# A recurrent layer with its r products on GpSimd, sums ahead of g, a root by Ln and Exp, products by element and no loop over pairs

**Profile.** How to read it: one execution, slowest core, us unless ns; L and a number is a source line. 1 busy time by engine, 2 the same in 40 slices (tenths; PEclk the granted TensorE clock), 3 DMA queues, 4 the chain that set the end, 5 groups by cost and what they waited for, 6 DMA issues and landing times.

```text
span 865.3 us, 12814 instructions
## 1 busy us (share of the span) xinstructions
PE 687.4 (79%) x4530; PEld 487.4 (56%) x4530; DVE 553.6 (64%) x1122; ACT 341.5 (39%) x940; POOL 138.6 (16%) x136
## 2 busy tenths in 40 slices
PE   5297687778998677788898678788899678887786
PEld 4133365556465555667465556566466466665665
DVE  3194367986358658997458657897439747824563
ACT  2004537445432137364442136454523147641111
POOL 5000032310201005220111005320111004402000
PEclk9659988999699889899799888989789899998998
DMA  2691034000000015000000015000000000000000
GB/s 74 144 351 36 1 96 92 2 4 3 1 1 8 27 47 127 2 4 3 1 1 8 27 47 128 1 4 3 0 1 8 1 13 1 2 1 1 0 1 12
DMA packets 15776, 27.80 MB, mean 32 GB/s; under 512 B 2892, under 2 KB 13692, under 8 KB 14332
## 3 DMA queue, kind: packets, MB, share of 16 engines
q1 hardware_dynamic: 11360, 16.80, 8.1%
q10 hardware_dynamic: 3648, 9.55, 3.1%
q0 software_dynamic: 704, 0.59, 0.3%
HBM read 21.41 MB, written 5.51 MB: 31 GB/s over the span
## 4 chain that ended last, share of the span: by engine, by line
PE 49%; DVE 23%; issue 16%; ACT 5%; POOL 4%; DMA 2%; ACTq 0%; DVEq 0%; SPq 0%; POOLq 0%
PE PB L1229 7%; PE PB L1215 5%; DVE MX L740 4%; PE PA L1171 4%; PE PB L1333 3%; PE PB L1402 3%; PE PA L1157 3%; PE PB L1391 3%; PE PB L1295 2%; PE PB L1353 2%; PE PB L1266 2%; POOL AREA_C L471 2%; PE PB L1303 2%; DVE XI L994 2%; PE PA L1131 1%
## 5 line engine op out<-in xcount | busy, mean ns | idle before, releaser
L740 DVE TENSOR_REDUCE MX<-PA 128x2 f32<-128x512 f32 x128 | 80.6, 677 | 20.7 <-PE PA L1131 20.5
L554 ACT ACTIVATE AREA_A<-PA 128x512 f32<-128x512 f32 x128 | 70.9, 594 | 51.5 <-PE PA L1157 50.5
L1058 PE MATMUL PA<-ident 128*128 128x256 bf16 x463 | 69.3, 293 | 22.9 <-issue 11.8
L1131 PE MATMUL PA<-KS,QS 96*128 96x256 bf16 x256 | 51.5, 317 | 21.5 <-DMA QS<-q_parts 15.6
L1058 PEld LDWEIGHTS PA<-ident 128*128 128x128 bf16 x463 | 46.5, 105 | 38.3 <-issue 21.8
L1157 PE MATMUL PA<-QS,KS 128*128 128x256 bf16 x256 | 50.0, 305 | 12.4 <-ACT AREA_A L554 9.8
L596 ACT ACTIVATE AREA_B<-AREA_B,NMX 128x128 f32<-128x128 f32 x128 | 49.4, 390 | 13.3 <-DVE NMX L872 13.2
L596 ACT ACTIVATE AREA_C<-AREA_C,NMX 128x128 f32<-128x128 f32 x128 | 49.5, 389 | 3.2 <-DVE NMX L872 2.3
L482 POOL TENSOR_TENSOR AREA_B<-AREA_B,LNT 128x512 f32<-128x512 f32 x16 | 20.1, 1266 | 184.2 <-DVE AREA_B L945 183.7
L1131 PEld LDWEIGHTS PA<-KS,QS 96*128 96x128 bf16 x256 | 22.4, 105 | 42.3 <-DVE MX L740 21.2
L1157 PEld LDWEIGHTS PA<-QS,KS 128*128 128x128 bf16 x256 | 20.1, 103 | 44.7 <-ACT AREA_A L554 31.2
(11 more groups left out here) (262 smaller groups left out, 1526.2 us busy)
## 6 DMA issues: line engine op xcount, KB each, us to landing
KS<-k_parts SPq DMA_DIRECT2D x12, 384.0 KB
QS<-q_parts SPq DMA_DIRECT2D x24, 192.0 KB
k_parts<-AREA_A SPq DMA_DIRECT2D x20, 128.0 KB, 2.4
W<-in_w_ff_dram ACTq DMA_DIRECT2D x2, 1024.0 KB, 11.7
W<-in_w_dram ACTq DMA_DIRECT2D x1, 2048.0 KB, 17.1
q_parts<-AREA_A SPq DMA_DIRECT2D x24, 64.0 KB, 2.1
WH<-in_wh_dram ACTq DMA_DIRECT2D x1, 1536.0 KB, 6.7
CTX<-in_ctxt_dram SPq DMA_DIRECT2D x4, 256.0 KB, 2.8
```

What stands on the lines that cost most here:

```text
L554: nc.scalar.activation(PT[:, u % (2 * G), :, :], PA[:, u % 2, :], ACT.Exp).then_inc(t_exp, 1)
L740: v.tensor_reduce(MX[:, b, :, h], PA[:, u % 3, :].rearrange("p (q k) -> p q k", q=2), AX.X, ALU.max).then_inc(s_max, 1)
L1058: nc.tensor.matmul(to, pattern[:, 0:128], pattern, start=True, stop=True)
L1131: last = mm(PA[:, u % 3, q * N:(q + 1) * N], QS[0:K_SCORES, b, h, q * 128:(q + 1) * 128], KS[0:K_SCORES, h, b * N:(b + 1) * N], start=True ...
```

**Starting point.**

| what | value |
|---|---|
| median of three runs | 864.68 us (859.77 to 864.91) |
| the profiled execution's own time | 866.99 us |
| its span | 865.3 us |
| TensorE matmul / VectorE / ScalarE / GpSimd busy | 687.4 / 553.6 / 341.5 / 138.6 us |
| mean granted clock of TensorE | 0.897 of full speed |
| the chain that ended last | TensorE 49%, VectorE 23%, issue 16%, ScalarE 5%, GpSimd 4% |

**Task.**

```python
xa = _ln(x, ln1_w, ln1_b)
...                                   # w, r, k, v, g from five mixes of xa and its shift
def step(s, rkvw):
    r_t, k_t, v_t, w_t = rkvw
    a = k_t[..., :, None] * v_t[..., None, :]
    out = jnp.einsum('bhi,bhij->bhj', r_t, u * a + s)
    s = a + w_t[..., :, None] * s
    return (s, out)
_, out = jax.lax.scan(step, s0, rkvw)
og = jnp.moveaxis(out, 0, 1).reshape(b, l, h, s_)      # 32 heads of 8
m = og.mean(-1, keepdims=True)
va = ((og - m) ** 2).mean(-1, keepdims=True)
og = ((og - m) / jnp.sqrt(va + 1e-05)).reshape(b, l, e) * gn_w + gn_b
x1 = x + og * g @ Wo.T
xc = _ln(x1, ln2_w, ln2_b)
...                                   # sx2: xc's shift
rr = jax.nn.sigmoid(xr2 @ Wfr.T)
kk = jnp.square(jax.nn.relu(xk2 @ Wfk.T))
return x1 + rr * (kk @ Wfv.T)
```

**Change tried.**

- Of the four r products of a pair (128x1024 elements each) GpSimd does three, behind the scans; VectorE keeps the last. The scans of a half now follow its own k*v product instead of both.
- The sums of the first half of the channels, and the bonus term's, run on TensorE ahead of the product for g, those of the second half behind it (phase `sum1`).
- The group norm's Sqrt on ScalarE and the reciprocal on VectorE become Ln and Exp with scale -0.5 on ScalarE; a small Ln on one column stands ahead of them.
- The products ff2, Wo and Wfv write each batch element to a PSUM bank of its own with its own signal, and VectorE's next steps go by element. The input of the product with Wfk is signalled ahead of that of Wfr.
- The loop of three trips is written out, and its register arithmetic with it.
- `AMONG` and `WARM` have new numbers. `WARM` adds up, by its table, to 145 filling matmuls a trip before and 179 after; for the first pair's stage A to 123 and 125, for the last pair's stage B to 247 and 256.

```diff
         PHASES_B += [("spread", e, half) for e in range(2) for half in range(2)]
-        PHASES_B += ["g3", "sum", "bonus", "centre", "gvar", "og", "wo"] + layer_ln(4) + ["xk", "fr", "fv"]
+        PHASES_B += ["sum", "g3", "sum1", "bonus", "centre", "gvar", "og", "wo"] + layer_ln(4) + ["xk", "fr", "fv"]
...
-                 (3, ('max', 2, 1)), (2, ('query', 1)), (2, ('score', 3, 0)), (1, ('max', 3, 0)), (2, ('score', 3, 1)),
-                 (1, ('exp', 3, 0)), (2, ('turn', 3, 1)), (1, ('sums', 3)), (1, ('turn', 3, 3)), (2, ('ctx', 3, 0)),
+                 (4, ('max', 2, 1)), (1, ('move', 2)), (1, ('exp', 2, 2)), (1, ('score', 3, 0)), (1, ('max', 3, 0)),
+                 (3, ('exp', 3, 0)), (2, ('turn', 3, 1)), (1, ('sums', 3)), (1, ('turn', 3, 3)), (2, ('ctx', 3, 0)),
                  (1, ('ln', 2)), (3, ('hat', 2)), (3, ('ff', 0)), (1, ('ff', 2)), (3, ('ff', 3)), (1, ('ln', 3)),
-                 (4, ('hat', 3)), (3, 'tx'), (1, ('mix', 0)), (1, ('mix', 1)), (3, ('mix', 2)), (1, ('mix', 3)),
-                 (2, ('mix', 4)), (3, 'v3'), (1, 'td2'), (1, 'r3'), (2, 'ruk'), (4, ('spread', 0, 1)),
-                 (4, ('spread', 1, 0)), (9, ('spread', 1, 1)), (1, 'bonus'), (1, 'centre'), (2, 'og'), (1, 'wo'))
+                 (4, ('hat', 3)), (3, 'tx'), (1, ('mix', 0)), (2, ('mix', 1)), (2, ('mix', 2)), (1, ('mix', 3)),
+                 (4, ('mix', 4)), (2, 'td1'), (1, 'v3'), (2, 'k3'), (2, 'ruk'), (2, ('spread', 0, 1)),
+                 (4, ('spread', 1, 0)), (3, ('spread', 1, 1)), (1, 'sum'), (2, 'g3'), (4, 'bonus'), (1, 'centre'),
+                 (2, 'og'), (1, 'wo'))
...
             walk(A=stage_a(eng, 0))
-            with eng.Fori(1, TRIPS) as it:
+            for it in range(1, TRIPS):
                 walk(A=stage_a(eng, it), B=stage_b(eng, it - 1))
             walk(B=stage_b(eng, TRIPS - 1))
...
+            for k in range(3):
+                e, half = k // 2, k % 2
+                yield ("spread", e, half)
+                js = slice(4 * half, 4 * half + 4)
+                pool.wait_ge(st_ready, due(st_ready, it, k + 1))
+                nc.gpsimd.tensor_tensor(ST3[:, e, js, :], ST3[:, e, js, :], R3[:, e, :].unsqueeze(1).to_broadcast([P, 4, T]),
+                                        ALU.mult).then_inc(y3_ready, 1)
...
+            nc.scalar.activation(cell_act[:, :], eps[:, :], ACT.Ln)
             act.wait_ge(cen_mm, due(cen_mm, it, 1))
             act.wait_ge(g3_ready, due(g3_ready, it, 1))
             nc.scalar.activation(Q3[:, :, :], PB[:, 2, :], ACT.Square).then_inc(cen_sq, 1)
             yield "gvar"
             act.wait_ge(gvar_mm, due(gvar_mm, it, 1))
-            nc.scalar.activation(XI[:, :, :], PB[:, 3, :], ACT.Sqrt, bias=eps[:, :]).then_inc(gsd_ready, 1)
+            link(act, "act_b", it, nc.scalar.activation(XI[:, :, :], PB[:, 3, :], ACT.Ln, bias=eps[:, :]))
+            nc.scalar.activation(XI[:, :, :], XI[:, :, :], ACT.Exp, scale=-0.5).then_inc(grsd_ready, 1)
...
-            def ln(i, src, names, meanwhile=None):
+            def ln(i, src, names, meanwhile=None, late=None):
                 yield ("ln", i)
-                for b in range(PAIR):
-                    last = v.bn_stats(BST[:, b, :], src[:, b, :])
-                step(last)
+                step(late(1) if late else [v.bn_stats(BST[:, b, :], src[:, b, :]) for b in range(PAIR)][-1])
...
+            def fed(b):
+                dve.wait_ge(ff2_mm, due(ff2_mm, it, b + 1))
+                v.tensor_tensor(X3[:, b, :], X3[:, b, :], PB[:, b, 0:N], ALU.add).then_inc(x4_ready, 1)
+                dve.wait_ge(x4_ready, due(x4_ready, it, b + 1))
+                return v.bn_stats(BST[:, b, :], X3[:, b, :])
...
+            def mixed(b):
+                dve.wait_ge(wo_mm, due(wo_mm, it, b + 1))
+
+                step(v.scalar_tensor_tensor(out=X3[:, b, :], in0=PB[:, b, 0:N], scalar=0.5, in1=X3[:, b, :], op0=ALU.mult,
+                                            op1=ALU.add))
+                return v.bn_stats(BST[:, b, :], X3[:, b, :])
...
+                if e:
+                    dve.wait_ge(st_ready, due(st_ready, it, 2))
...
-                dve.wait_ge(kv_ready, due(kv_ready, it, 2 * e + 2))
-                for js in (range(4), range(4, D3)):
-                    for j in js:
+                    dve.wait_ge(kv_ready, due(kv_ready, it, 2 * e + half + 1))
+                    for j in range(4 * half, 4 * half + 4):
                         last = v.tensor_tensor_scan(ST3[:, e, j, :], WS[:, e, :, :].rearrange("p b t -> p (b t)"),
                                                     KV3[:, j, :, :].rearrange("p b t -> p (b t)"), 0.0, ALU.mult, ALU.add)
-                    step(last)
-                    v.tensor_tensor(ST3[:, e, js[0]:js[0] + 4, :], ST3[:, e, js[0]:js[0] + 4, :],
-                                    R3[:, e, :].unsqueeze(1).to_broadcast([P, 4, T]), ALU.mult).then_inc(y3_ready, 1)
+                    if (e, half) != (1, 1):
+                        last.then_inc(st_ready, 1)
+                    else:
+                        step(last)
+                        v.tensor_tensor(ST3[:, e, js, :], ST3[:, e, js, :], R3[:, e, :].unsqueeze(1).to_broadcast([P, 4, T]),
+                                        ALU.mult).then_inc(y3_last, 1)
...
-            dve.wait_ge(gsd_ready, due(gsd_ready, it, 1))
-            step(v.reciprocal(XI[:, :, :], XI[:, :, :]))
+            dve.wait_ge(grsd_ready, due(grsd_ready, it, 1))
             step(v.tensor_tensor(RUK[:, :, :], RUK[:, :, :], XI[:, :, :], ALU.mult))
...
-                v.scalar_tensor_tensor(out=XI[:, e, :], in0=SX[:, e, :], scalar=cv("mk", e), in1=LNT[:, e, :],
-                                       op0=ALU.mult, op1=ALU.add)
+                last = v.scalar_tensor_tensor(out=XI[:, e, :], in0=SX[:, e, :], scalar=cv("mk", e), in1=LNT[:, e, :],
+                                              op0=ALU.mult, op1=ALU.add)
+            last.then_inc(xk_ready, 1)
+            for e in range(2):
                 last = v.scalar_tensor_tensor(out=XR[:, e, :], in0=SX[:, e, :], scalar=cv("mr", e), in1=LNT[:, e, :],
                                               op0=ALU.mult, op1=ALU.add)
-            last.then_inc(xk_ready, 1)
+            last.then_inc(xr_ready, 1)
...
+            for b in range(PAIR):
+                dve.wait_ge(fv_mm, due(fv_mm, it, b + 1))
+
+                step(v.scalar_tensor_tensor(out=FR[:, b, :], in0=FR[:, b, :], scalar=1.0, in1=PB[:, 2 + b, 0:N], op0=ALU.add,
+                                            op1=ALU.mult))
+                v.scalar_tensor_tensor(out=FR[:, b, :], in0=FR[:, b, :], scalar=0.5, in1=X3[:, b, :], op0=ALU.mult,
+                                       op1=ALU.add).then_inc(yo_ready, 1)
...
+            def project_by_element(bank, w, src, done, n=2):
+
+                for b in range(PAIR):
+                    for c in range(n):
+                        last = mm(PB[:, bank + b, 0:N], src(c, b), w(c), start=(c == 0), stop=(c == n - 1))
+                    last.then_inc(done, 1)
...
+            yield "sum"
+            pe.wait_ge(ruk_ready, due(ruk_ready, it, 1))
+            pe.wait_ge(kv_ready, due(kv_ready, it, 3))
+            for c in range(2):
+                mm(PB[:, 1, c * T:(c + 1) * T], SEL[:, 0, :], RUK[:, c, :], start=True, stop=True)
+            for j in range(D3):
+                if j % 4 == 0:
+                    pe.wait_ge(y3_ready, due(y3_ready, it, j // 4 + 1))
+                mm(PB[:, 0, 0:T], GATHER[:, D3 - 1 - j:D3 - 1 - j + P], ST3[:, 0, j, :], start=(j == 0), stop=(j == D3 - 1))
             yield "g3"
             pe.wait_ge(kv_ready, due(kv_ready, it, 4))
             project(3, lambda c, e: W3[:, c, 3, e * P:(e + 1) * P], lambda c: XMX[4][:, c, :]).then_inc(g3_mm, 1)
+            yield "sum1"
+            for j in range(D3):
+                if j == 0:
+                    pe.wait_ge(y3_ready, due(y3_ready, it, 3))
+                if j == 4:
+                    pe.wait_ge(y3_last, due(y3_last, it, 1))
+                last = mm(PB[:, 0, T:2 * T], GATHER[:, D3 - 1 - j:D3 - 1 - j + P], ST3[:, 1, j, :],
+                          start=(j == 0), stop=(j == D3 - 1))
             last.then_inc(bonus_mm, 1)
...
-            project_rows(0, lambda c: W3[:, c, 4, :], lambda c, b: XI[:, c, b * C:(b + 1) * C]).then_inc(wo_mm, 1)
+            project_by_element(0, lambda c: W3[:, c, 4, :], lambda c, b: XI[:, c, b * C:(b + 1) * C], wo_mm)
...
```

More of the change, by code:

```diff
@@ L185, in four_layers @@
         SDV = sb("SDV", [P, PAIR])
+        cell_act = sb("cell_act", [P, 1])
         VEP = sb("VEP", [P, PAIR])
@@ L267, in four_layers @@
         sp_mm, kv_ready = sem("sp_mm", 4), sem("kv_ready", 4)
-        y3_ready, ruk_ready = sem("y3_ready", 4), sem("ruk_ready")
+        st_ready, y3_ready, y3_last, ruk_ready = sem("st_ready", 3), sem("y3_ready", 3), sem("y3_last"), sem("ruk_ready")
         bonus_mm, o3_ready = sem("bonus_mm"), sem("o3_ready")
[L270 to L274, removed]
```

(87 more changed lines are left out.)

14 lines of the change are left out of this document (7 added, 7 removed), and 20 rows, old and new, of the table WARM.

**After the run.** Faster: a run takes 3.9% less time than it did.

The changed kernel took 828.0 us (median of four runs, 827.0 to 833.4) beside 864.8 us for the kernel before, a ratio of 0.961 with a 95% interval of 0.957 to 0.966. Measured once more in a later session it took 830.4 us beside 858.7, a ratio of 0.970 (0.965 to 0.974). The gain is thus 28 to 37 us. Of the kernel before with the loop written out, the first profiled execution (860.7 us) was disturbed, while its other four took 845.2 to 847.7 us, so nothing is concluded from the clock in its trace.

The account below looks back on a forecast made before the run. TensorE was taken to bound a trip up to the end of the sums, then the norm chain; stage B alone the last part. Gains of 7.9 us there and 7.2 in each of three trips made 29, taken as 25: 840 us, range 827 to 853.

Parts of the forecast that it names:

- the written-out loop: At each trip's turn: writing out the loop saves the branch, perhaps 0.3 us a trip; the table load behind it stays.
- the root: In the group norm: the 3.36 us reciprocal gives way to an Exp of about 0.7 us and a link, 2.6 us less a pair.
- the r products: Three of four leave VectorE, 1.23 us each; last scan ends about 3.7 us earlier: 3 us in last part, 0.5 a trip.
- the new order of the sums: Behind the spreads: the first half of the sums, 3.6 us, runs ahead of g and hides under scans.
- the products by element: VectorE starts on half of a 0.69 us step early; with ff2, wo, fv and earlier xk about 2.3 us a pair.
- The new merge: In the trips: puts work of stage A (next pair) behind the sums of stage B (current pair), 1.5 us a trip.
- The rival: TensorE, full in trips, pays for merge and 34 more filling matmuls, about 4 us a trip: about 870 us; no own chance.

**Why the prediction was right in direction and range, and which of its terms were mis-sized.**

The prediction was 840 us, 25 us below, and 828.0 us was measured (28 us below in the second measure). The direction held; the sum came out near by terms that were wrong in both directions, so its nearness is luck. In us over the whole kernel, forecast and then shown: the written-out loop 0.9, then 10 to 12; the root 10.4, then 5.9; the r products 4.5, then 1.4 in the stretch that holds them; the new order of the two stages 4.5 behind the sums, then nothing there and 7.9 ahead of them, which largely made up for what the new order of the sums would have lost; the products by element 9.2, then 3.7 behind the root.

**The main cause of the gain, its largest single part, is the loop written out.** The prediction gave a turn 0.3 us, the branch. In the trace of the kernel before, a turn holds up VectorE for 3.0 us and TensorE for 5.9 us with no releaser in the profile, and TensorE then restarts at half clock, so that the next first normalisation step begins 8.1 us after the end of a trip and not 2.5. Three trips have two turns, 11.3 us by these rows. With the loop alone written out, the kernel took 10.1 us less (847.3 beside 857.4) and 11.6 us less in a second measure (849.8 beside 861.4), 27 to 41% of the gain. The row that would have told it was in the trace before: VectorE's first step of a trip with 3.04 us of idle time "from issue". The prediction read only the end of the third trip, where no turn follows and the next step came at once.

**The root was sized at 2.6 us a pair and gave 1.5.** The prediction replaced the reciprocal of 3.36 us by an Exp of 0.7 us and a link. The group norm's part fell from 8.64 to 7.18 us in each of four pairs, 5.9 us and not 10.4. The missing piece is a table load of 1.28 us between Ln and Exp. The Sqrt's own load had run beside a matmul of 1.12 us before, so that it cost next to nothing. The Trainium skill's page "ScalarE: Activation LUTs", section "Table sets: the hidden batching unit", has Ln and then Exp in one set with one load; this trace differs, a load of 1283 ns stands ahead of the Exp in all four pairs, and the measurement decides.

**The products by element were sized at 2.3 us a pair.** From the root to the last step 0.6 to 0.9 us went in a trip, and 3.2 us in the last part. Of those 3.2, 1.8 are TensorE's clock and not the steps: in the profiled execution of the kernel before, the product with Wo took 3.78 us at a granted clock of 0.50; with the loop alone written out and the same steps it took 1.99 us at 1.00, and the part fell from 19.4 to 17.7 us. So the steps gave 1.5. ff2's share lies in a stretch whose length the clock sets, and could not be told apart.

**The r products on GpSimd were sized at 3 us in the last part and 0.5 in a trip.** The stretch from the bonus product to the end of the sums grew by 1.1 us in the last part and shrank by 0.8 in a trip. The step that failed is that the last scan would end 3.7 us earlier, the scans running on at 0.66 us each. A scan that meets GpSimd's product takes up to 1.85 us, so the three products moved in a pair, 3.7 us, cost 3.0 us of scans (12.1 us over four pairs), and in the last part the last scan ended 0.8 us earlier (20.03 us behind the start of the bonus product and not 20.85). The loss there is TensorE's: it waited 3.04 us for a k*v product, its clock fell to 0.50, 16 matmul instructions of the sums took 5.67 us and not 3.6, and the 24 filling matmuls and g came behind them. With ff2 for both elements at once and all else as changed, the wait was the same, the clock stayed at 1.00, and the stretch took 24.5 us and not 27.4. So some 3 us of it are the clock, which also cost the kernel before time in this place (its product for g took 3.61 us and not 1.9). With all r products back on VectorE the stretch took 1.6 us more in a trip and 25.7 us in the last part.

**The new merge, the table of where stage A's phases stand, was sized at 1.5 us a trip, and was counted for the steps behind the sums.** With both tables of before (the merge and the filling matmuls) in the changed kernel it took 838.3 us against 830.4, so by the medians the tables together are worth 7.9 us. But they are worth it ahead of the end of the sums: behind the root a trip took 21.9 us with the old tables and 22.0 with the new, while the stretch from the bonus product to the end of the sums took 27.8 us with the old merge, 23.9 with the new and 24.8 in the kernel before. The new merge is what makes the new order of the sums a gain.

**The rival did not come.** It had the new merge and 34 more filling matmuls cost some 4 us a trip, 12 us in all. With the old table of filling matmuls the changed kernel took a ratio of 0.963 to the kernel before, inside the span of 0.961 to 0.970 of the changed kernel: no cost and no gain that can be told. The merge, as said, was a gain.

**Open.** In the two profiled executions the largest difference, 14.0 of 39 us, lies in a stretch between the feed-forward sum and the bonus product that the prediction gave nothing but the start of ff2's sum by element: a second fall of TensorE's clock comes there in all three trips of the kernel before (10 to 12 us long in two) and in none of the changed kernel. Putting the tables back does not bring it back (31.3 us with both old; with the old filling alone it came in one trip of three, 33.8 us), and the kernel before with its loop written out showed short falls and 33 us in its second trace. With ff2 for both elements at once it came in 8 of 9 trips, by element in 3 of 21, but that step alone neither brings nor bars it. Part of the 37 us of the first measure is thus what these executions happened to show; the second measure, 28 us or 3.0%, is what a row of kernels adds up to: writing the loop out took 1.3 to 1.4% off the kernel before, all the new steps on the old tables a further 0.9 to 1.0%, and the new tables 0.7%. Each of these ratios has an interval of about half a per cent or more to either side.

**What to carry to other kernels.**

A loop's turn is costed at the first row behind it on each engine, at a trip that is followed by another, and with the clock that TensorE restarts at; it is not the branch. Before work moves from VectorE to GpSimd, look at which VectorE steps will run beside it: here two-input scans paid back most of what the move saved. A stretch in which TensorE's clock differs between two traces is compared at the same clock before a step gets the credit: here two such places held 1.8 and 3 us. A function split into two activations is costed with the table load between them until a trace shows that there is none.

**What the runs showed of the hardware.**

- A turn of this loop costs 5.6 us (8.1 us against 2.5), at 12,814 executed instructions against 11,868 with the loop written out. In the 9 us around a turn the instruction queues of the kernel before moved these packets (queue, count, MB, share):

```profile
q8 instruction: 2, 0.03, 2.0%
q14 instruction: 2, 0.02, 0.8%
```

  and around the same place in the changed kernel these:

```profile
q14 instruction: 1, 0.01, 0.2%
```

  At the end of the third trip, where no turn follows, they moved none in the kernel before. That the engines wait there for the loop's instructions to be loaded again fits this, and is argued, not shown.
- A scan with both inputs in SBUF takes up to 1.85 us beside a GpSimd product and 0.66 us without; the k*v product, which reads one input from PSUM, takes 1.19 us beside it and 1.22 without. The Trainium skill's page "SBUF — State Buffer", section "SBUF: two separate sides", says that a VectorE instruction with two SBUF inputs and a GpSimd instruction that reads SBUF exclude each other; this trace agrees, with a longest scan of 1849 ns beside GpSimd products of 2.35 us.
- TensorE's clock stood at 0.50 (1.2 GHz) for some 12 us, from 622 to 634 us in the third trip of the kernel before, while its matmuls followed each other without a gap. What set this off could not be isolated.
- The same wait of TensorE need not have the same end: behind 3.28 us its clock was 0.50 in one trace and 1.00 in another of the same steps, and behind 3.04 us likewise.
